# Attention with experts: zero fills in eight parts, row maxima sent by SyncE, value products spread over 12 slots

## The edit

The four zero fills, at slot 0 of groups 2 to 5, become eight of half the size at the places of `FILL_AT`. The DMAs of the row maxima are issued by SyncE instead of ScalarE. The stores of a sequence's pieces and the loads of its stacks stand later in the order: 36, 42, 47 and 50 in place of 24, 30, 33 and 41. The four `pv` parts of a group stand at slots 53, 57, 61 and 65 in place of 55, 57, 59 and 62, `ot` at 67 in place of 64, and the four `otr` of a sequence three slots later.

```diff
--- before.py
+++ after.py
@@ -62,10 +62,11 @@
 
 NEG_SLOTS = (19, 21, 26)
 P2_AT = 38
-PV_SLOTS = (P2_AT + 17, P2_AT + 19, P2_AT + 21, P2_AT + 24)
-OT_AT = P2_AT + 26
-OTR_SLOTS = (6, 8, 10, 12)
-FILL_PARTS = 4
+PV_SLOTS = (P2_AT + 15, P2_AT + 19, P2_AT + 23, P2_AT + 27)
+OT_AT = P2_AT + 29
+OTR_SLOTS = (9, 11, 13, 15)
+FILL_AT = ((3, 14), (4, 2), (4, 10), (4, 18), (7, 14), (8, 2), (8, 10), (8, 18))
+FILL_PARTS = len(FILL_AT)
 
 TAIL_CHAIN = {"otr": 0, "ontr": 2, "oproj": 4, "ln2": 6, "norm2": 9, "h2tr": 12, "logit": 14, "rank": 16.9, "send": 17,
               "gap": 19}
@@ -97,7 +98,7 @@
     put(0, 18, ("bc", B - 1))
     put(2, 19, ("b1tr",))
     for i in range(FILL_PARTS):
-        put(2 + i, 0, ("fill", i))
+        put(*FILL_AT[i], ("fill", i))
     for b in range(1, B):
         g = NG * (b - 1)
         t = turn(b)
@@ -105,9 +106,9 @@
                       (76, ("v", b))):
             put(g, n, it)
 
-        for n, pair in zip((17, 23, 24, 25, 29, 30, 32, 33), [t[i:i + 2] for i in range(0, len(t), 2)]):
+        for n, pair in zip((17, 23, 36, 25, 29, 42, 32, 47), [t[i:i + 2] for i in range(0, len(t), 2)]):
             put(g, n, *pair)
-        put(g, 41, ("stack", b, 0), ("stack", b, 1))
+        put(g, 50, ("stack", b, 0), ("stack", b, 1))
     for b in range(B - 1):
         g = NG * b + 6
         for q in range(NT):
@@ -427,6 +428,15 @@
                                 sp.dma_start(stack_k[i][row:row + MPIECES, :, :].rearrange("r h (n s) -> r (h n) s", s=P),
                                              ones_b[0:MPIECES, :].unsqueeze(1).broadcast_to([MPIECES, SLOTS_H * NT, P])
                                              ).then_inc(ones_ld, 16)
+                elif it[0] == "mtr":
+                    g = it[1]
+                    b, s0, n = g // NG, (g % NG) * PAIR, MPIECES * PAIR * NT
+                    sp.wait_ge(freed(it), reads(it))
+                    for a in range(HALVES):
+                        row = a * ROWT + KROWS
+                        sp.dma_start(stack_q[b % 2][row:row + MPIECES, s0:s0 + PAIR, :]
+                                     .rearrange("r h (n s) -> r (h n) s", s=P), neg_t[g % 2][a * n:(a + 1) * n, :]
+                                     ).then_inc(mrow_ld[g % 4], 16)
                 elif it == ("load",):
                     for b in range(2, B):
                         sp.dma_start(x_sb[:, b * NT:(b + 1) * NT, :],
@@ -932,13 +942,6 @@
                     if g >= 2:
                         act.wait_ge(mrow_ld[(g - 2) % 4], 16 * HALVES * ((g - 2) // 4 + 1))
                     nc.scalar.copy(neg_t[g % 2][:, :], m).then_inc(freed(it), 1)
-                    act.wait_ge(freed(it), reads(it))
-                    b, s0, n = g // NG, (g % NG) * PAIR, MPIECES * PAIR * NT
-                    for a in range(HALVES):
-                        row = a * ROWT + KROWS
-                        act.dma_start(stack_q[b % 2][row:row + MPIECES, s0:s0 + PAIR, :]
-                                      .rearrange("r h (n s) -> r (h n) s", s=P), neg_t[g % 2][a * n:(a + 1) * n, :]
-                                      ).then_inc(mrow_ld[g % 4], 16)
                 elif kind == "ontr":
                     if it[1]:
                         act.wait_ge(misc_full, MISC["logit", it[1] - 1, 0, NT] + 1)
```

## The computation

```python
h = layernorm(x) * (1 + ca) + sa
Q, K, V = rope(proj(h, W_Q)), rope(proj(h, W_K)), proj(h, W_V)
scores = where(causal, einsum('bhsd,bhtd->bhst', Q, K) / sqrt(8), -inf)
attn = softmax(scores, axis=-1)
x = x + ga * einsum('bsd,ed->bse', einsum('bhst,bhtd->bhsd', attn, V), W_O)
h = layernorm(x) * (1 + cb) + sb
# top 2 of 8 experts of each token, at most 320 tokens for an expert and choice:
# out = sum_e w[t, e] * (gelu(h @ W1[e] + b1[e]) @ W2[e] + b2[e])
x = x + gb * moe(h)
```

## Where the time went without the edit

| | before |
|---|---|
| median of 3 runs (us) | 401.01 (398.83 to 402.81) |
| profiled execution: its time, its span (us) | 401.24, 399.5 |
| granted TensorE clock, mean | 0.809 |
| busy, share of the span: TensorE, VectorE, ScalarE, GpSimd | 68%, 59%, 36%, 39% |
| chain that ended last: TensorE, VectorE, DMA, issue, ScalarE, GpSimd | 45%, 22%, 9%, 8%, 7%, 6% |
| of it, the transfer of row maxima into stack_q | 7% |

### Its profile

One profiled execution on the slowest core, in us unless ns is written; L12 is line 12 of the kernel. 1 busy time (PEld: TensorE's weight loads), 2 busy tenths in 40 slices (PEclk: granted clock), 3 DMA queues, 4 the chain that ended last, 5 costly groups with the idle time before them and its releaser, 6 DMA issues.

```text
span 399.5 us, 6737 instructions
## 1 busy us (share of the span) xinstructions
PE 272.8 (68%) x2526; PEld 168.6 (42%) x2526; DVE 234.0 (59%) x576; ACT 144.1 (36%) x209; POOL 156.9 (39%) x191
## 2 busy tenths in 40 slices
PE   3342747497886895769889798965128999999200
PEld 2111323153323442434444253434118999999200
DVE  4579896167646286578686869327635444540045
ACT  2110124164553452534556355641006433333050
POOL 5351446001730033736040435176700465567622
PEclk9957766686969596958999899885559999999855
DMA  5079039920189000169200210010123333312182
GB/s 171 0 212 162 15 93 266 272 49 2 42 238 160 3 1 2 46 155 192 91 0 3 75 36 3 2 54 2 46 78 120 106 121 119 113 51 72 34 236 80
DMA packets 38336, 35.19 MB, mean 88 GB/s; under 512 B 4251, under 2 KB 34564, under 8 KB 38304
## 3 DMA queue, kind: packets, MB, share of 16 engines
q1 hardware_dynamic: 33280, 24.78, 25.5%
q0 software_dynamic: 3584, 9.07, 7.5%
q10 hardware_dynamic: 1440, 0.92, 0.8%
HBM read 18.06 MB, written 16.92 MB: 88 GB/s over the span
## 4 chain that ended last, share of the span: by engine, by line
PE 45%; DVE 22%; DMA 9%; issue 8%; ACT 7%; POOL 6%; ACTq 2%; SPq 0%; POOLq 0%; DVEq 0%
PE ps L766 9%; PE ps L853 8%; PE ps L659 7%; DMA stack_q<-neg_t 7%; PE ps L839 6%; DVE mx L1086 6%; PE ps L667 3%; PE ps L710 3%; ACT probs L922 2%; ACT probs L964 2%; DVE probs L1243 2%; DVE xhat L1001 1%; POOL rstd L547 1%; ACT o_t L928 1%; PE ps L787 1%
## 5 line engine op out<-in xcount | busy, mean ns | idle before, releaser
L922 ACT ACTIVATE probs<-ps 128x1024 f32<-128x1024 f32 x80 | 81.4, 1028 | 86.3 <-PE ps L667 73.7
L1086 DVE TENSOR_REDUCE mx<-ps 128x2 f32<-128x768 f32 (+1 forms) x96 | 79.4, 863 | 24.7 <-PE ps L667 24.4
L621 POOL DMA_INDIRECT back_dram<-probs,dst x40 | 42.1, 1052 | 45.3 <-DVE probs L1221 35.6
L667 PE MATMUL ps<-halves 64*128 64x128 bf16 (+2 forms) x640 | 54.9, 254 | 0.0
L766 PE MATMUL ps<-probs,v_sb 128*32 128x256 f32 (+3 forms) x512 | 54.4, 507 | 0.8 <-ACT probs L922 0.8
L659 PE MATMUL ps<-stack_q,stack_k 50*128 50x512 bf16 (+3 forms) x256 | 35.6, 341 | 23.3 <-DMA stack_q<-neg_t 12.4
L613 POOL DMA_INDIRECT slot_dram<-h,slot x32 | 32.2, 1005 | 37.4 <-DVE slot L1177 28.8
L667 PEld LDWEIGHTS ps<-halves 64*128 64x128 bf16 x640 | 32.8, 108 | 17.6 <-issue 7.2
L964 ACT ACTIVATE probs<-ps,b_t 128x640 f32<-128x640 f32 x32 | 25.4, 796 | 39.8 <-PE ps L839 38.9
L659 PE MATMUL ps<-stack_k,stack_q 48*128 48x512 bf16 (+3 forms) x256 | 36.1, 347 | 4.3 <-ACT probs L922 3.4
L853 PE MATMUL ps<-rope_s,probs 128*128 128x128 f32 x320 | 37.1, 275 | 0.2 <-ACT probs L964 0.2
(11 more groups left out here) (158 smaller groups left out, 428.8 us busy)
## 6 DMA issues: line engine op xcount, KB each, us to landing
piece_k<-piece SPq DMA_DIRECT2D x24, 128.0 KB, 2.5
slot_dram<-empty POOLq DMA_DIRECT2D x4, 660.0 KB, 8.5
probs<-slot_dram SPq DMA_DIRECT2D x8, 330.0 KB, 3.6
piece_q<-piece SPq DMA_DIRECT2D x18, 128.0 KB, 2.4
stack_q<-piece_q SPq DMA_DIRECT2D x6, 384.0 KB, 6.9
stack_k<-piece_k SPq DMA_DIRECT2D x6, 384.0 KB, 10.8
back_dram<-empty POOLq DMA_DIRECT2D x4, 512.0 KB, 9.7
rope_c<-in_L_ffn_W SPq DMA_DIRECT2D x8, 256.0 KB, 4.0
```

What stands on the lines that cost most here:

```text
L621: pool.indirect_dma_start(back_dram[:, :], bass.IndirectOffsetOnAxis(ap=dst[:, e, n:n + 1], axis=0), y_sb[e % 2][:, n, :], None, bounds_ch ...
L667: last = nc.tensor.matmul(diagonals, select[r, :], mask[r, 0:n, at:at + hi - lo], start=False, stop=select is bottom, skip_group_check=True)
L922: nc.scalar.activation(probs[:, g % 2, u, :, :], pair(it), ACT.Exp, scale=SCALE).then_inc(exp_done, 1)
L1086: last = nc.vector.tensor_reduce(mx[g % 2][:, :, j, tiles - 1], to[:, :, col:col + tiles * P], AX.X, ALU.max)
```

## Expected

In the attention stage no engine was taken to be full; the order of the queues and the transfers set the pace. The terms summed as 401 - 10 - 2 - 1 + 2 = 390 us, range 380 to 399.

## Measured

Run time went down by 5.0%.

The changed kernel takes 380.77 us (380.07 to 381.81), the kernel before 400.9 us beside it: a ratio of 0.950, with a 95% interval of 0.945 to 0.955. The profiled execution took 380.85 us, its span is 379.0 us.

What follows compares the result with a forecast made beforehand.

Steps and rivals of the forecast that it cites:

- The fills: Attention stage: the first long transfer of row maxima, 11.49 us, was taken to collide with fills GpSimd issues together.
- The order of stores and loads: Attention stage: maxima transfers of 8.86 and 5.83 us collide with the next batch's stores and stack loads, issued ahead by SyncE.
- About 10 of the 12.4 us of waits: Attention stage: TensorE stands still 12.4 us in three waits for the row maxima; about 10 us expected back.
- 1 us beyond the waits, for evener mixing and the clock: Attention stage: value products mix more evenly with scores, fewer stops keep the clock nearer 1.00; 1 us gained.
- the bound for two slow stretches: Stretches 60:85 and 110:135: at 270 matmuls in 25 us, 50 us would become 33, so 17 us at most.
- 2 us for ScalarE's issues: Attention stage: ScalarE loses 32 issues of 0.62 us, 19.8 us, most of it in idle time; about 2 us gained.
- 2 us lost to the bank that the value products hold: Products hold a PSUM bank 14 of 20 slots instead of 9, small products queue; with fills near groups 4 and 8, 2 us lost.
- The strongest case for slower: TensorE waits some 1 us per small product in each of 16 groups, transfer waits only move: 407 us; slower 0.07.
- the forecast's 11 us: Attention stage: 10 us back from TensorE's waits for the row maxima plus 1 us beyond the waits.

## Looking back

### Why the forecast had the right cause and half the size

The main cause of the measured 20 us is that the row maxima, 4 KB a transfer, no longer travel behind bulk transfers and are no longer issued by ScalarE. With the fills, the issuer and the order changed and the value products left as they were, the kernel took 383.35 us against 401.31; with the value products alone 401.58. Not quite half of the gain is time in which TensorE stood still, 9.8 us; the rest, 11.0 us, is matmuls that ran at a higher clock. The forecast of 390 us priced the first and nearly left out the second, and 380.77 us lies only 0.8 us inside its range of 380 to 399.

**The fills.** The forecast took the longest transfer of the maxima, 11.49 us, to be held up by fills issued together. Right in the main: splitting and spreading the fills alone gave 390.7 us, and that stop of 7.7 us disappeared. The fills were not alone, as SyncE's stack loads were issued at 63.42 us, just ahead of the maxima at 63.67, and with the fills spread they came behind them. Either can do it: with the maxima issued by SyncE, the fills left together and the loads late, TensorE stopped for 9.46 us before any load was issued, and with the fills spread and the loads early for 8.68 us.

**The order of stores and loads.** The forecast named stores and stack loads as what delays the other two. Right: with them put back early in the changed kernel the time was 395.57 us, TensorE waiting 14.1 us for maxima. The Trainium skill, on its page "DMA: Bandwidth & Descriptors", in "Issuing engines are not separate DMA queues", says that transfers started by ScalarE, SyncE and GpSimd run on the same 16 DMA engines and interleave. The trace agrees: maxima issued by ScalarE took 11.49 us beside fills issued by GpSimd and stack loads issued by SyncE.

**About 10 of the 12.4 us of waits.** Too much for the waits themselves: 5.2 us of them are left, so 7.2 came back. The forecast did not see that in the changed order the third group's maxima follow the stack loads of the second sequence; there TensorE stands still 4.77 us.

**1 us beyond the waits, for evener mixing and the clock.** This is the step that failed: the clock's part alone measures 11.0 us. In the attention groups the same 1869 matmuls were busy 175.08 us before and 164.04 after, of which 64.6 and 39.3 us at the lower level of the clock. The rows around the stop in the kernel before show it (windows; the column behind the counts is the granted clock):

```profile
68.20:75.80 7.60, 0.00 (x0) 0.00 (x0) 0.62 (x2) 0.00 (x0) 0.00 (x0) 0.80 1.04 276
75.85:79.00 3.15, 3.15 (x29) 1.15 (x29) 1.00 (x2) 1.02 (x1) 0.00 (x0) 0.50 1.04 274
79.00:82.00 3.00, 3.00 (x33) 1.55 (x31) 1.72 (x3) 2.10 (x3) 0.00 (x0) 0.50 0.99 189
```

For 7.6 us TensorE does nothing; for the next 6.15 us its clock is 0.50, the lower level of 1.2 GHz. In this stretch a 512-column score matmul takes 0.61 us, later 0.39:

```profile
75.85 0.61 PE L659 MATMUL ps<-stack_q,stack_k 50*128 50x512 bf16 x2 [7.69 <-DMA stack_q<-neg_t]
...
118.33 0.39 PE L659 MATMUL ps<-stack_q,stack_k 50*128 50x512 bf16 x2
```

In the kernel after, the second group runs on without such a stop, and the clock is 1.00 by the end of it:

```profile
63.00:69.00 6.00, 6.00 (x77) 2.72 (x71) 4.66 (x8) 2.88 (x5) 0.00 (x0) 0.84 0.57 168
69.00:75.50 6.50, 6.17 (x85) 3.37 (x81) 5.41 (x8) 4.85 (x7) 0.00 (x0) 1.00 1.04 157
```

This stop was thus paid twice, once as a wait and once as slow matmuls behind it. The Trainium skill describes this on its page "TensorE: Matmul & The Clock Gate", in "HAM oscillation — how this bites in real kernels": a wait for a DMA lets the clock drop, and the work after it starts cold. This trace agrees, by 0.61 against 0.39 us. How the 11.0 us share out over the single stops was not parted. The forecast had the number in hand: it gave 17 us, waits included, as the bound for two slow stretches, and then took 10 for all waits and 1 beyond them.

**2 us for ScalarE's issues.** Too little in the changed kernel: with ScalarE issuing the maxima again it took 391.33 us, 10.6 more than the changed kernel. There 8.0 us of TensorE's waits are for a copy that stands behind the issues on ScalarE, against 3.5 us in the changed kernel, but TensorE waits for no transfer of maxima, and its time without a matmul is nearly the same, 45.7 against 45.4 us in the groups. The loss is in the matmuls, 171.3 us against 164.0: one wait of 2.63 us for the copy is over at 108.37 us and the clock is 0.50 from 110.1 to 113.4, while behind the wait of 1.18 us at the same place of the changed kernel it stays 1.00. This price holds for the new spacing of the value products; with the old one the issuer was not changed alone.

**2 us lost to the bank that the value products hold.** Alone they moved the time by less than can be measured (ratio 0.998 to 1.004). Under the changed transfers they brought 383.35 us to 380.77; the two ratios to the kernel before, 0.955 (0.950 to 0.959) and 0.950 (0.945 to 0.955), overlap, so that a gain of 2.6 us is likely but not shown. The bank's price is in the trace: small products that wait until `neg_t` has emptied the one free bank cost TensorE 2.8 and 2.2 us, more than the 2 us forecast. What the spacing buys is fewer waits for VectorE's maxima: 3.9 us, against 9.6 with the value products at their old slots and 10.1 in the kernel before. The strongest case for slower, a wait of 1 us for the held bank in each of 16 groups, did not come: those waits occur in five places. Its 407 us did not add up either, as 16 us on top of 401, with the waits for transfers only moved, make 417.

Adding the measured terms: 9.8 us less idle time and 11.0 us of shorter matmuls make the 20.8 us of the attention groups. That the forecast's 11 us come near the idle time is in part luck: the waits for transfers gave back 7.2 us and not 10, those for VectorE's maxima 6.2 us that it had not priced, and the held bank took 5.0. The clock, the other half, it put at next to nothing.

### What to carry to other kernels

A small transfer that an engine waits for must be ahead of the bulk ones in time, and splitting the bulk or changing the queue is not enough: with the maxima moved to SyncE and the loads left ahead of them on it, some 14 of 20 us were lost. When such a wait lies on TensorE, price it with the granted clock of the stretch behind it as well: compare matmuls per window with an undisturbed window rather than adding up the rows of waits. Read the clock stretch by stretch, as its mean over an execution says little: two executions of the changed kernel, at 0.834 and 0.865, took 380.7 and 380.85 us. And before spreading work over more slots, look at what stands ahead of its consumer on every engine: here the later copy fell right behind two DMA issues of 0.6 us each, TensorE waited 8.0 us for it, and the spacing alone gained nothing.

### What the runs showed of the hardware that was not expected

After the stop of 7.6 us the granted clock stayed at 0.50 for the whole of the next 6.15 us, with TensorE busy without a gap in them (6.15 us busy). DMA issues were also not all of one length for the issuer. In the kernel before, two issues of maxima on ScalarE took (timeline of ScalarE, merged rows)

```profile
55.39 1.90 ACTq L939 DMA_DIRECT2D stack_q<-neg_t  x2
...
109.47 2.29 ACTq L939 DMA_DIRECT2D stack_q<-neg_t  x2
...
121.43 1.28 ACTq L939 DMA_DIRECT2D stack_q<-neg_t  x2
```

and three issues of `piece_k` on SyncE took 5.08 us at 108.81. Busy DMA engines do not account for it: their share was 1.11 beside the pair of 1.28 us (121.40 to 122.70) and 0.04 beside the pair of 1.90 us (55.40 to 57.30). What makes an issue longer was not isolated by a run.
